# Psi of a graph block from three one-pass products, issued behind the next batch's output product, with edits to the leaf's bisection and to the copies

## The chip, the cores and the metric

One Trainium2 chip, a program on its 8 cores. The 128 batches are split, 16 to each core; the eigenvector part that all batches need is computed whole on every core. The metric is the device time in microseconds (us) of the slowest core. Lower is better.

## The reference, cut to what matters

```python
degv = A.sum(axis=0) + A.sum(axis=1) - jnp.diagonal(A)
...
_, U = jnp.linalg.eigh(Ln)                       # 120 x 120, once
agg = jnp.einsum('vn,bvd->bnd', U, features)     # features: relu(layernorm(x))
h = jax.nn.relu(agg @ W1 + b1)
out = h @ W2 + b2                                # 120 x 512 for each batch
...
g_x = _maxpool2(_pw_conv(x, g_w, g_b)).transpose(0, 2, 1)
theta_x = _pw_conv(x, th_w, th_b).transpose(0, 2, 1)
phi_x = _maxpool2(_pw_conv(x, ph_w, ph_b))       # 128 x 256 after pooling
f = jnp.einsum('blc,bcm->blm', theta_x, phi_x)
f_div_C = jax.nn.softmax(f, axis=-1)
y = jnp.einsum('blm,bmc->blc', f_div_C, g_x).transpose(0, 2, 1)
...
return jnp.einsum('nv,bvd->bnd', U, z) + z       # z = batch norm of y's product, + out
```

`x` inside is `out`. The kernel never forms theta: since theta is linear in `out`, the scores are `out^T Psi` with Psi = (th_w | th_b)^T phi, a 121 x 256 matrix for each batch.

## The kernel before, in words

Each core first turns the adjacency into a tridiagonal matrix by reflections, one step for each column, and finds one eigenvector by bisection, a leaf of 15 rows being solved on the way. Most of that is a serial chain of small VectorE (DVE) instructions, with short products of TensorE (PE) between. `bisect` runs twice: `bisect(1, LEAF, ...)` for the 15 rows of the leaf, where the step loop waits for it, and `bisect(2, N, ...)` for all 120 rows. In it the comparison `below` and the sum `CC` are made over 120 x 10 numbers in both calls; `count_shifts` on PE then adds up `CC`. The layer norm and the first product of all batches (`Y`) run on ScalarE (ACT), GpSimd (POOL) and PE behind this.

Then comes the loop over the 16 batches. Each engine has a `turn(b)` with its own order written out by hand, and engines meet at semaphores only; each engine works its queue in order. Most products are made of halves: a float32 operand is split in an upper part, rounded to the one-pass type, and a lower part, the rest, and three products (upper x upper, lower x upper, upper x lower) are added up in PSUM (`parts`). A plain float32 product, as Psi is here, shows as two matmul records.

One turn b of the loop before, by engine, in the order of the queues:

- PE: `h_of(b+1)`, `phi_g(b)` (six products of 512 columns from `outH`, `outL`), `final_a(b-1)`, `psi_gt(b)` (Psi from `thb` and `phP`, then the g product from `gP`), `out_of(b+1)`, `turn_probs(b-1)` (eight transposes of the normalised probabilities, in two halves), `scores(b)` (twelve products), `final_b(b-1)`.
- DVE: `pool_phi` (`phP`), `sums(b-1)` (`rsum`), `pool_g` (`gP`), `lower_h(b+1)` (`hTL`), `lower_psi_g` (`psiL`, then `gTL`), `keep_out(b+1)` (`outA`, then its upper part `outH`), `lower_probs(b-1)` (`prL`, twice), `scores_max` (`nmax`), `residual(b-1)` (`res`).
- ACT: `stage1(b+1)` (`hTH`, `hT`), `stage1b` (`psiH`, then `gTH`), `stage2(b-1)` (`prH`, twice), `softmax` (four exponentials).
- POOL: `fetch(b+1)` (`yb`), `lower_out(b)` (`outL`), `normalise(b-1)` (`prn`, two halves).
- The queue of SyncE stores each result and loads the next residual; the change leaves it alone.

`scores(b)` waits for `psiL`; `out_of(b+1)` waits for `hTL`; `turn_probs` waits for each half of `prn`. Ahead of the loop POOL runs `fetch(0)`, `lower_out(0)`, `fetch(1)`, `fetch(2)`, and PE's first `phi_g(0)` stands behind `h_of(1)`, which needs `fetch(1)`.

Of the kernel before, what the change touches and what calls it, by code (L numbers as in the profile page):

```python
# [16 lines left out]
F32, F32R = mybir.dt.float32, mybir.dt.float32r  # L17
ACT = mybir.ActivationFunctionType
# [77 lines left out]
def gnn_block(nc, x, adj, W1, b1, W2, b2, g_w, g_b, th_w, th_b, ph_w, ph_b, wo_w, wo_b,  # L96
              bn_gamma, bn_beta, bn_mean, bn_var, consts, out):
    _, at = shape_constants()
    with ExitStack() as ctx:
        def sb(name, *shape):  # L100
            return ctx.enter_context(nc.sbuf_tensor(name, list(shape), F32))
# [4 lines left out]
        def sem(name):  # L106
            return ctx.enter_context(nc.semaphore(name))
# [135 lines left out]
        fwH = sbr("fwH", P, 3, HID)  # L243
        fwL = sbr("fwL", P, 3, HID)
        phP = sb("phP", P, 2, HALF)
        gP = sb("gP", P, 2, HALF)
        nmax = sb("nmax", P, 2, DC)
        ssum = sb("ssum", P, 2, DC)
# [87 lines left out]
        s_psl = sem("psi_lower_ready")  # L336
        s_phmm = sem("phi_product")
        s_ph = sem("phi_pooled")
        s_gmm = sem("g_product")
        s_g = sem("g_pooled")  # L340
        s_psmm = sem("psi_product")
# [81 lines left out]
        def _(dve):  # L423
# [13 lines left out]
            def lower(to, a, up):  # L437
                return TT(to, a, up.bitcast(F32), ALU.subtract)
# [54 lines left out]
            def shifted(q, n, tried):  # L493

                return q[:, 0:n * tried].rearrange("p (i k) -> p i k", k=tried)

            def by_shift(v, n, tried):
                return v.unsqueeze(2).broadcast_to([P, n, tried])

            def by_row(v, n, tried):  # L500
                return v.unsqueeze(1).broadcast_to([P, n, tried])

            def bisect(call, n, a, e, an):
# [54 lines left out]
                ch.link(TS(wk, w, 1.0 / (N * TRIED_FIRST + 1), None, ALU.mult))  # L558
                ch.link(TS(sg[:, 0:TRIED_FIRST], spread, wk, lo, ALU.mult, ALU.add))
                counts(TRIED_FIRST)  # L560
                below = shifted(Qs, N, TRIED_FIRST)
                ch.link(TT(below, by_row(cnt[:, 0:TRIED_FIRST], N, TRIED_FIRST), by_shift(index, N, TRIED_FIRST), ALU.is_le))
                dve.tensor_reduce(CC[:, :], below, AX, ALU.add).then_inc(s_ind, 1)

                dve.wait_ge(s_cs, call)
                ch.link(TT(t1[0:N], bank[2][0:N, 0:1], wk[0:N], ALU.mult))
                ch.mark(TT(lo[0:N], lo[0:N], t1[0:N], ALU.add))
                ch.mark(dve.tensor_copy(w, wk))
                ch.reset()

# [873 lines left out]
            def keep_out(b, par):  # L1444

                dve.wait_ge(s_omm, b + 1)
                if b >= 1:
                    dve.wait_ge(s_ol, b)
                TT(outA[0:N, :], bank[1][0:N, :], b2_all[0:N, :], ALU.add).then_inc(s_o, 1)
                if b >= 2:  # L1450
                    dve.wait_ge(s_fa, b - 1)
                dve.wait_ge(s_o, b + 1)
                upper(outH[0:N1, par, :], outA[0:N1, :]).then_inc(s_oh, 1)
# [3 lines left out]
                dve.wait_ge(s_h, b + 1)  # L1457
                lower(hTL[:, par, :], hT[:, par, :], hTH[:, par, :]).then_inc(s_hl, 1)

            def lower_psi_g(b, par):  # L1460

                dve.wait_ge(s_ps, b + 1)
                lower(psiL[0:N1, par, :], bank[2][0:N1, 0:HALF], psiH[0:N1, par, :]).then_inc(s_psl, 1)
                dve.wait_ge(s_gt, b + 1)
                lower(gTL[:, par, :, :], bank[3][:, 0:2 * N].rearrange("p (m n) -> p m n", m=2),
                      gTH[:, par, :, :]).then_inc(s_gtl, 1)

            def pool_phi(b, par):

                dve.wait_ge(s_phmm, b + 1)  # L1470
                if b >= 2:
                    dve.wait_ge(s_gtmm, b - 1)
                dve.tensor_reduce(phP[:, par, :], bank[2][:, :].rearrange("p (m t) -> p m t", t=2),
                                  AX, ALU.max).then_inc(s_ph, 1)

# [33 lines left out]
            def turn(b, par, more=True):  # L1509
                pool_phi(b, par)  # L1510
                if b >= 1:
                    sums(b - 1, 1 - par)
                pool_g(b, par)
                if more:
                    lower_h(b + 1, 1 - par)
                lower_psi_g(b, par)
                if more:
                    keep_out(b + 1, 1 - par)
                if b >= 1:
                    lower_probs(b - 1, 1 - par)  # L1520
                scores_max(b, par)
                if b >= 1:
                    residual(b - 1, 1 - par)
# [12 lines left out]
        def _(act):  # L1536
# [136 lines left out]
            act.activation(fwH[0:N1, 0:2, :], bank[3][0:N1, 0:2 * HID].rearrange("p (g h) -> p g h", g=2), ACT.Copy)  # L1673
            act.activation(b2_all[:, :], bank[4][:, :], ACT.Copy)
            act.activation(w2H[:, :], w2_sb[:, :], ACT.Copy)

            act.wait_ge(s_bn, 4)
            act.activation(woS[0:N, :], wo_sb[0:N, :], ACT.Copy, scale=bnw[0:N, 1:2])
# [18 lines left out]
                act.activation(hTH[:, par, :], bank[1][:, 0:N], ACT.Relu, bias=b1_col[:, :])  # L1697
                act.activation(hT[:, par, :], bank[1][:, 0:N], ACT.Relu, bias=b1_col[:, :]).then_inc(s_h, 1)

            def stage1b(b, par):  # L1700

                act.wait_ge(s_psmm, b + 1)
                if b >= 2:
                    act.wait_ge(s_fmm, b - 1)
                act.activation(psiH[0:N1, par, :], bank[2][0:N1, 0:HALF], ACT.Copy).then_inc(s_ps, 1)
                act.wait_ge(s_gtmm, b + 1)
                if b >= 2:
                    act.wait_ge(s_fin, b - 1)
                act.activation(gTH[:, par, :, :], bank[3][:, 0:2 * N].rearrange("p (m n) -> p m n", m=2),
                               ACT.Copy).then_inc(s_gt, 1)  # L1710
# [21 lines left out]
            def turn(b, par, more=True):  # L1732
                if more:
                    stage1(b + 1, 1 - par)
                stage1b(b, par)
                if b >= 1:
                    stage2(b - 1, 1 - par)
                softmax(b, par)
# [9 lines left out]
        def _(pool):  # L1748
# [89 lines left out]
            for b in range(2, BATCH):  # L1838
# [10 lines left out]

            pool.wait_ge(s_fp, 2)  # L1850
            pool.tensor_tensor(w2L[:, :], w2_sb[:, :], w2H[:, :].bitcast(F32), ALU.subtract)
            pool.tensor_tensor(fwL[0:N1, 0:2, :], fw[0:N1, 0:2, :], fwH[0:N1, 0:2, :].bitcast(F32),
                               ALU.subtract).then_inc(s_fold, 1)

# [12 lines left out]
            def fetch(b, par):  # L1867

                pool.wait_ge(s_act, b + 1)
                if b >= 2:  # L1870
                    pool.wait_ge(s_hmm, b - 1)
                pool.tensor_copy(yb[0:N, par, :], Y[0:N, b * HID:(b + 1) * HID]).then_inc(s_yb, 1)

            def lower_out(b, par):
# [2 lines left out]
                pool.tensor_tensor(outL[0:N1, par, :], outA[0:N1, :], outH[0:N1, par, :].bitcast(F32),  # L1877
                                   ALU.subtract).then_inc(s_ol, 1)

            fetch(0, 0)  # L1880
            lower_out(0, 0)
            fetch(1, 1)
            fetch(2, 0)
            lower_out(1, 1)
            normalise(0, 0)
            for b in range(2, BATCH - 2):
                fetch(b + 1, (b + 1) % 2)
                lower_out(b, b % 2)
                normalise(b - 1, (b - 1) % 2)
            fetch(BATCH - 1, 1)  # L1890
            for b in (BATCH - 2, BATCH - 1):
                lower_out(b, b % 2)
                normalise(b - 1, (b - 1) % 2)
            normalise(BATCH - 1, 1)

        @block.tensor
        def _(pe):
# [14 lines left out]

                return v.broadcast_to([v.shape[0], n])

            def count_shifts(call):

                pe.wait_ge(s_ind, call)
                mm(bank[2][0:N, 0:1], CC[0:N, :], ones[0:N, 0:1], start=True, stop=True).then_inc(s_cs, 1)

            def leaf_begin():  # L1920

                mm(bank[2][0:1, 0:1], LQ[0:N, N - 1:N], ident[0:N, N - 1:N], start=True, stop=True).then_inc(s_lt, 1)
                pe.wait_ge(s_lt, 2)
                mm(bank[2][:, 16:16 + 2 * LEAF + 1], ones[0:1, :], LR[0:1, :], start=True, stop=True).then_inc(s_lt, 1)
                count_shifts(1)
                pe.wait_ge(s_setv, 4)
                for i in range(3):
                    l_ = pe.transpose(bank[2][0:1, 64 + 16 * i:64 + 16 * i + LEAF], lv[0:LEAF, i:i + 1],
                                      ident[0:LEAF, 0:LEAF])
                l_.then_inc(s_tb, 1)  # L1930
# [93 lines left out]
                last_.then_inc(s_ymm, 1)  # L2024

            reflectors()
            count_shifts(2)

            transposes(0, 0)
            transposes(1, 1)  # L2030
# [91 lines left out]
                mm(bank[2][:, :], wh[1], ol_, start=False, stop=True).then_inc(s_phmm, 1)  # L2122
                mm(bank[3][:, :], wh[0], ol_, start=False, stop=True).then_inc(s_gmm, 1)

            def psi_gt(b, par):

                pe.wait_ge(s_ph, b + 1)
                mm(bank[2][0:N1, 0:HALF], thb[:, :], phP[:, par, :], start=True, stop=True).then_inc(s_psmm, 1)
                pe.wait_ge(s_g, b + 1)
                for m in range(2):  # L2130
                    l_ = mm(bank[3][:, m * N:(m + 1) * N], gP[:, par, m * P:(m + 1) * P], woU[:, :],
                            start=True, stop=True)
                l_.then_inc(s_gtmm, 1)
# [42 lines left out]
            def turn(b, par, more=True):  # L2176
                if more:
                    h_of(b + 1, 1 - par)
                phi_g(b, par)
                if b >= 1:  # L2180
                    final_a(b - 1, 1 - par)
                psi_gt(b, par)
                if more:
                    out_of(b + 1, 1 - par)
                if b >= 1:
                    turn_probs(b - 1, 1 - par)
                scores(b, par)
                if b >= 1:
                    final_b(b - 1, 1 - par)
# [41 lines left out]
```

## Time and profile before

| what | value |
|---|---|
| median of 3 runs | 718.71 us (717.97 to 728.42) |
| the profiled execution | 719.77 us, span of its slowest core (core 6) 717.9 us |
| spans of the eight cores | 714.4 to 717.9 us |
| mean granted TensorE clock of core 6 | 0.927 of 2.4 GHz |
| busy share of the span | DVE 90%, PE 56%, POOL 39%, ACT 34% |

The profile shows one execution, on its slowest core. Matmul ends are modelled, and a matmul that waits behind another in PE's pipeline counts as busy; the starts of successive matmuls say how fast PE goes. A DVE instruction that follows another without a wait is recorded from about 0.08 us before the end of the one ahead. Idle time in square brackets names what ended it.

### The profile page before, as it was taken

What the parts mean: (1) busy time and instruction counts of PE and PEld (TensorE: products, weight loads), DVE (VectorE), ACT (ScalarE), POOL (GpSimd) and SP (SyncE); (2) the same over time, 40 slices, a digit from 0 to 9 for tenths busy, and PEclk for the clock granted to TensorE, in tenths of its full rate; (3) what the DMA queues carried; (4) which work ended last, traced back from release to release, by engine and by line L of the source; (5) the groups of instructions that cost most, each with busy time, mean ns of one, the idle gap of its engine ahead of it and who ended that gap; (6) DMA issues with size and microseconds to landing.
All of it is one profiled execution on the core that took longest, in us unless ns stands there. A gap on an engine that the chain in (4) does not pass through costs nothing.

```text
span 717.9 us, 13945 instructions; the slowest of 8 cores (714.4 to 717.9 us)
## 1 busy us (share of the span) xinstructions
PE 399.5 (56%) x2444; PEld 319.2 (44%) x2444; DVE 646.0 (90%) x4708; ACT 246.9 (34%) x965; POOL 281.4 (39%) x1166
## 2 busy tenths in 40 slices
PE   4992037776665544433323512763000499999995
PEld 3882036665554443322211411551000377887773
DVE  6778999999999999999999899999999578888883
ACT  1220013333333434333332221992000145454542
POOL 1661026666666655555555000332000034444441
PEclk9999999999999999999999999996555589999997
DMA  5000000000000000000000000340000002112121
GB/s 93 1 2 0 0 2 0 3 2 1 2 1 2 3 1 2 1 2 2 1 2 3 0 14 7 90 109 3 0 0 0 0 18 66 56 55 56 56 68 44
DMA packets 9404, 13.87 MB, mean 19 GB/s; under 512 B 2666, under 2 KB 3298, under 8 KB 9315
## 3 DMA queue, kind: packets, MB, share of 16 engines
q1 hardware_dynamic: 9315, 12.97, 6.9%
q14 instruction: 69, 0.57, 0.3%
q8 instruction: 20, 0.33, 0.2%
HBM read 9.03 MB, written 3.93 MB: 18 GB/s over the span
## 4 chain that ended last, share of the span: by engine, by line
DVE 52%; PE 23%; issue 18%; ACT 3%; DMA 2%; POOL 2%; POOLq 0%; DVEq 0%; ACTq 0%; SPq 0%
PE bank L2090 10%; DVE F L1005 3%; DVE yv L972 3%; DVE bank L963 2%; DVE bank L993 2%; DVE bank L956 2%; PE bank L2155 2%; DVE q L1010 2%; DVE lf L794 2%; DMA xin<-in_x_dram 2%; DVE nw L997 2%; DVE qg L1024 2%; DVE k L1019 2%; DVE rv L981 1%; DVE Qs L542 1%
## 5 line engine op out<-in xcount | busy, mean ns | idle before, releaser
L1583 ACT ACTIVATE sq<-bank 119x1 f32<-119x1 f32 (+58 forms) x118 | 19.6, 166 | 255.7 <-PE bank L1958 255.7
L1966 PE MATMUL bank<-F,yv 119*119 119x2 f32 (+58 forms) x236 | 42.9, 250 | 104.1 <-DVE yv L972 102.7
L1966 PEld LDWEIGHTS bank<-F,yv 119*119 119x119 f32 (+58 forms) x236 | 32.6, 192 | 125.2 <-DVE yv L972 125.1
L1938 PE MATMUL bank<-C,F 118*118 118x118 f32 (+58 forms) x236 | 53.5, 322 | 34.3 <-DVE F L1000 32.1
L1777 POOL TENSOR_TENSOR colp<-LQ,RPS 118x1 f32<-118x1 f32 (+58 forms) x117 | 22.0, 188 | 103.9 <-ACT RPS L1545 103.7
L1877 POOL TENSOR_TENSOR outL<-outA,outH 121x512 fp32r<-121x512 f32 x16 | 20.7, 1293 | 99.6 <-DVE outH L435 99.6
L1863 POOL TENSOR_TENSOR prn<-pr,rsum 128x512 f32<-128x512 f32 x32 | 33.2, 1059 | 56.0 <-DVE rsum L1493 56.0
L1938 PEld LDWEIGHTS bank<-C,F 118*118 118x118 f32 (+58 forms) x236 | 32.2, 190 | 44.4 <-DVE F L1000 41.9
L1946 PE MATMUL bank<-C,F 118*118 118x118 f32 (+58 forms) x236 | 51.4, 313 | 0.0
L1962 PE MATMUL bank<-F,LQ 119*119 119x1 f32 (+58 forms) x236 | 40.5, 240 | 0.0
L1971 PE MATMUL bank<-C,cols 118*118 118x1 f32 (+58 forms) x234 | 40.3, 240 | 0.1
L1553 ACT ACTIVATE RXS<-bank,qg 118x118 f32<-118x118 f32 (+58 forms) x118 | 35.6, 302 | 11.4 <-DVE qg L1024 9.8
L1765 POOL TENSOR_TENSOR xsb<-SB,F 119x1 f32<-119x1 f32 (+58 forms) x118 | 21.9, 186 | 42.7 <-DVE SB L978 39.2
L1720 ACT ACTIVATE pr<-bank,nmax 128x256 f32<-128x256 f32 x64 | 29.5, 474 | 25.2 <-DVE nmax L1486 25.2
L1958 PE MATMUL bank<-F 119*119 119x4 f32 (+58 forms) x236 | 36.3, 223 | 2.2 <-DVE F L476 1.0
L1962 PEld LDWEIGHTS bank<-F,LQ 119*119 119x119 f32 (+58 forms) x236 | 37.2, 212 | 0.0
L1958 PEld LDWEIGHTS bank<-F 119*119 119x119 f32 (+58 forms) x236 | 34.7, 199 | 5.5 <-DVE F L476 1.3
L1545 ACT ACTIVATE RPS<-bank,F 118x118 f32<-118x118 f32 (+58 forms) x118 | 36.2, 307 | 1.7 <-PE bank L1938 1.4
L1946 PEld LDWEIGHTS bank<-C,F 118*118 118x118 f32 (+58 forms) x236 | 36.7, 210 | 0.0
L1780 POOL TENSOR_TENSOR LQ<-LQ,RPS 117x117 f32<-117x117 f32 (+58 forms) x118 | 36.1, 306 | 0.3 <-ACT RPS L1545 0.3
L1971 PEld LDWEIGHTS bank<-C,cols 118*118 118x118 f32 (+58 forms) x234 | 36.0, 208 | 0.4
L1789 POOL TENSOR_TENSOR LQ<-LQ,RXS 117x117 f32<-117x117 f32 (+58 forms) x118 | 35.9, 304 | 0.4 <-ACT RXS L1553 0.4
(572 smaller groups left out, 1723.6 us busy)
## 6 DMA issues: line engine op xcount, KB each, us to landing
xin<-in_x_dram SPq DMA_DIRECT2D x16, 240.0 KB, 2.9
xres<-in_x_dram SPq DMA_DIRECT2D x16, 240.0 KB, 3.0
out_dram<-res SPq DMA_DIRECT2D x16, 240.0 KB, 2.5
w_sb<-in_L_gnn_W_dram SPq DMA_DIRECT2D x2, 256.0 KB
C<-consts_dram SPq DMA_DIRECT2D x1, 326.0 KB, 4.3
gwb<-in_L_gnn_g_w_dram SPq DMA_DIRECT2D x1, 60.0 KB
thb<-in_L_gnn_th_w_dram SPq DMA_DIRECT2D x1, 60.0 KB
phb<-in_L_gnn_ph_w_dram SPq DMA_DIRECT2D x1, 60.0 KB
```

The costliest lines, as they stand in the source:

```text
L1545: act.activation(RPS[0:n, k % 2, 0:n], bank[0][0:n, 0:n], ACT.Copy, scale=F[0:n, 3 * k + 3:3 * k + 4]).then_inc(s_rx, 1)
L1553: act.activation(RXS[0:n, k % 2, 0:n], RX[k % 2][0:n, 0:n], ACT.Copy, scale=qg[0:n, k:k + 1]).then_inc(s_rx, 1)
L1780: pool.tensor_tensor(A1[r, r], A1[r, r], RPS[r, par, r], ALU.subtract).then_inc(s_Aq, 1)
L1789: pool.tensor_tensor(A1[r, r], A1[r, r], RXS[r, par, r], ALU.subtract).then_inc(s_A, 1)
L1863: pool.tensor_tensor(prn[:, half_, :], pr[:, half_, :], rsum[:, par, half_].unsqueeze(2).broadcast_to([P, DC // 2, HALF]), ALU.mult).then_ ...
L1938: mm(bank[0][0:n, 0:n], spread(F[0:n, 3 * k + 4:3 * k + 5], n), ident[0:n, 0:n], start=True, stop=True).then_inc(s_row, 1)
L1946: mm(RX[k % 2][0:n, 0:n], spread(F[0:n, 3 * k + 3:3 * k + 4], n), ident[0:n, 0:n], start=True, stop=True).then_inc(s_xrow, 1)
L1958: mm(bank[3][0:m, 0:4], spread(x_k, m), F[0:m, 3 * k:3 * k + 4], start=True, stop=True).then_inc(s_dx, 1)
L1962: mm(bank[7][0:m, 0:1], LQ[0:m, 0:m], x_k, start=True, stop=True).then_inc(s_ax, 1)
L1966: mm(bank[4][0:m, k:k + 129:128], spread(yv[0:m, k:k + 1], m), F[0:m, 3 * k + 2:3 * k + 4], start=True, stop=True).then_inc(s_dy, 1)
L1971: mm(bank[5][0:m, k:k + 1], spread(cols[0:m, k:k + 1] if k >= 1 else LQ[0:m, m - 1:m], m), ident[0:m, m - 1:m], start=True, stop=True).the ...
L2090: l_ = mm(to, a[p], b[q], start=start and i == 0, stop=stop and i == 2)
```

## The change

Psi is made of three one-pass products from halves of theta's weights (`thH`, `thL`) and of the pooled phi (`phH`, `phL`). ACT makes `phH` (new `upper_phi`), POOL `phL` (new `lower_phi`, between `lower_out` and `normalise`). On PE the g product now comes first (`gt`), then `out_of(b+1)`, then Psi (`psi`). ACT writes `gTH` ahead of `psiH`; on DVE `lower_psi` moves behind `keep_out(b+1)`. `thH` and `thL` are made once, ahead of the loop. POOL's `fetch(1)` moves ahead of `lower_out(0)`. In `bisect` the comparison, its sum and the small updates run over `n` rows, so over 15 in the leaf's call.

```diff
-                below = shifted(Qs, N, TRIED_FIRST)
-                ch.link(TT(below, by_row(cnt[:, 0:TRIED_FIRST], N, TRIED_FIRST), by_shift(index, N, TRIED_FIRST), ALU.is_le))
-                dve.tensor_reduce(CC[:, :], below, AX, ALU.add).then_inc(s_ind, 1)
+                below = shifted(Qs, n, TRIED_FIRST)
+                ch.link(TT(below, by_row(cnt[:, 0:TRIED_FIRST], n, TRIED_FIRST), by_shift(index[:, 0:n], n, TRIED_FIRST), ALU.is_le))
+                dve.tensor_reduce(CC[:, 0:n], below, AX, ALU.add).then_inc(s_ind, 1)
...
-                mm(bank[2][0:N, 0:1], CC[0:N, :], ones[0:N, 0:1], start=True, stop=True).then_inc(s_cs, 1)
+                mm(bank[2][0:n, 0:1], CC[0:N, 0:n], ones[0:N, 0:1], start=True, stop=True).then_inc(s_cs, 1)
...
 DVE, pool_phi:
                 if b >= 2:
-                    dve.wait_ge(s_gtmm, b - 1)
+                    dve.wait_ge(s_psmm, b - 1)
 DVE, turn:
                 if more:
                     lower_h(b + 1, 1 - par)
-                lower_psi_g(b, par)
+                lower_g(b, par)
                 if more:
                     keep_out(b + 1, 1 - par)
+                lower_psi(b, par)
...
 ACT:
+            act.activation(thH[:, :], thb[:, :], ACT.Copy)
...
+            def upper_phi(b, par):
+                act.wait_ge(s_ph, b + 1)
+                if b >= 2:
+                    act.wait_ge(s_psmm, b - 1)
+                act.activation(phH[:, par, :], phP[:, par, :], ACT.Copy).then_inc(s_phh, 1)
...
-                stage1b(b, par)
+                upper_phi(b, par)
+                upper_g(b, par)
+                upper_psi(b, par)
...
 POOL:
+            pool.tensor_tensor(thL[:, :], thb[:, :], thH[:, :].bitcast(F32), ALU.subtract)
...
+            def lower_phi(b, par):
+                pool.wait_ge(s_phh, b + 1)
+                if b >= 2:
+                    pool.wait_ge(s_psmm, b - 1)
+                pool.tensor_tensor(phL[:, par, :], phP[:, par, :], phH[:, par, :].bitcast(F32),
+                                   ALU.subtract).then_inc(s_phl, 1)
             fetch(0, 0)
+            fetch(1, 1)
             lower_out(0, 0)
-            fetch(1, 1)
+            lower_phi(0, 0)
             fetch(2, 0)
             lower_out(1, 1)
+            lower_phi(1, 1)
             normalise(0, 0)
             for b in range(2, BATCH - 2):
                 fetch(b + 1, (b + 1) % 2)
                 lower_out(b, b % 2)
+                lower_phi(b, b % 2)
                 normalise(b - 1, (b - 1) % 2)
...
 PE:
-            def psi_gt(b, par):
-                pe.wait_ge(s_ph, b + 1)
-                mm(bank[2][0:N1, 0:HALF], thb[:, :], phP[:, par, :], start=True, stop=True).then_inc(s_psmm, 1)
+            def psi(b, par):
+                pe.wait_ge(s_phh, b + 1)
+                mm(bank[2][0:N1, 0:HALF], thH[:, :], phH[:, par, :], start=True, stop=False)
+                mm(bank[2][0:N1, 0:HALF], thL[:, :], phH[:, par, :], start=False, stop=False)
+                pe.wait_ge(s_phl, b + 1)
+                mm(bank[2][0:N1, 0:HALF], thH[:, :], phL[:, par, :], start=False, stop=True).then_inc(s_psmm, 1)
+            def gt(b, par):
                 pe.wait_ge(s_g, b + 1)
...
-                psi_gt(b, par)
+                gt(b, par)
                 if more:
                     out_of(b + 1, 1 - par)
+                psi(b, par)
                 if b >= 1:
                     turn_probs(b - 1, 1 - par)
```

## Rows read from the trace of the kernel before

**Rows 1.** The page: busy tenths of VectorE (DVE) in 40 equal slices.
```profile
DVE  6778999999999999999999899999999578888883
```

**Rows 2.** Stretches: length, busy us by engine, granted clock.
```profile
300.00:320.00 20.00, 8.02 (x84) 6.02 (x83) 19.90 (x213) 7.40 (x36) 11.04 (x61) 1.00 0.01 2
...
578.00:580.00 2.00, 2.00 (x12) 1.79 (x12) 1.50 (x3) 1.24 (x1) 0.00 (x0) 0.69 0.00 0
600.00:698.00 98.00, 98.00 (x546) 77.75 (x546) 83.85 (x154) 49.99 (x163) 43.07 (x47) 1.00 0.21 60
```

**Rows 3.** The chain of waits over one turn: start us, length us, what.
```profile
622.88 0.24 PE bank L2117
...
624.99 0.54 PE bank L2128 x2
...
627.12 0.87 PE bank L2155 x8
...
631.20 0.24 PE bank L2117
```

**Rows 4.** The same turn on DVE: start us, length us, instruction.
```profile
624.09 0.69 DVE L1473 TENSOR_REDUCE phP<-bank 128x256 f32<-128x512 f32 x1 [0.69 <-PE bank L2122]
...
625.36 0.77 DVE L438 TENSOR_TENSOR hTL<-hT,hTH 128x120 fp32r<-128x120 f32 x1
626.04 0.41 DVE L438 TENSOR_TENSOR psiL<-bank,psiH 121x256 fp32r<-121x256 f32 x1
...
627.16 0.69 DVE L1449 TENSOR_TENSOR outA<-bank,b_all 120x512 f32<-120x512 f32 x1
627.96 0.43 DVE L435 CAST outH<-outA 121x512 fp32r<-121x512 f32 x1
```

**Rows 5.** The same turn, weight loads of TensorE, waits in brackets.
```profile
625.49 0.52 PEld L2131 LDWEIGHTS bank<-woU,gP 128*128 128x128 f32 x4 [0.38 <-DVE gP L1479]
626.17 0.18 PEld L2090 LDWEIGHTS bank<-w2H,hTH 128*120 128x120 f32 x1 [0.16 <-DVE hTL L438]
...
627.73 0.19 PEld L2090 LDWEIGHTS bank<-psiH,outH 121*128 121x128 f32 x1
```

**Rows 6.** The same turn on POOL.
```profile
624.94 2.08 POOL L1863 TENSOR_TENSOR prn<-pr,rsum 128x512 f32<-128x512 f32 x2 [3.48 <-DVE rsum L1493]
```

**Rows 7.** Instructions by line and shape: busy us, mean ns, idle before.
```profile
L1705 ACT ACTIVATE psiH<-bank 121x256 fp32r<-121x256 f32 x16 | 6.2, 387 | 16.6 <-PE bank L2128 16.6
...
L1675 ACT ACTIVATE w2H<-w_sb 128x512 fp32r<-128x512 f32 x1 | 0.6, 642 | 0.0
...
L1852 POOL TENSOR_TENSOR fwL<-fw,fwH 121x256 fp32r<-121x256 f32 x1 | 0.7, 717 | 0.0
```

**Rows 8.** The end of the leaf bisection's first count, by time.
```profile
67.63 0.42 DVE L554 TENSOR_REDUCE cnt<-Qs 128x10 f32<-128x150 f32 x1
68.08 1.41 DVE L562 TENSOR_TENSOR Qs<-cnt,C 128x1200 f32<-128x1200 f32 x1
69.53 1.40 DVE L563 TENSOR_REDUCE CC<-Qs 128x120 f32<-128x1200 f32 x1
...
70.98 0.56 PE L1918 MATMUL bank<-C,CC 120*120 120x1 f32 x2 [11.68 <-DVE CC L563]
```

**Rows 9.** Turn 0, all engines, in order of time.
```profile
570.16 1.26 POOL L1877 TENSOR_TENSOR outL<-outA,outH 121x512 fp32r<-121x512 f32 x1 [74.13 <-DVE outH L435]
...
571.80 0.75 PE L2099 MATMUL bank<-U,yb 120*128 120x120 f32 x2 [2.92 <-POOL yb L1872]
...
574.74 0.69 DVE L1473 TENSOR_REDUCE phP<-bank 128x256 f32<-128x512 f32 x1 [4.66 <-PE bank L2122]
...
575.94 0.27 DVE L438 TENSOR_TENSOR hTL<-hT,hTH 128x120 fp32r<-128x120 f32 x1
...
578.61 0.41 PE L2090 MATMUL bank<-psiH,outH 121*128 121x256 f32 x1
```

**Rows 10.** The last turn, weight loads of the second transposes.
```profile
701.59 0.42 PEld L2155 LDWEIGHTS bank<-C,prn 128*128 128x128 f32 x4 [0.52 <-POOL prn L1863]
```

More of the change, by code:

```diff
@@ L245, in gnn_block @@
         phP = sb("phP", P, 2, HALF)
+        phH = sbr("phH", P, 2, HALF)
+        phL = sbr("phL", P, 2, HALF)
+        thH = sbr("thH", P, N1)
+        thL = sbr("thL", P, N1)
         gP = sb("gP", P, 2, HALF)
@@ L338, in gnn_block @@
         s_ph = sem("phi_pooled")
+        s_phh = sem("phi_upper_ready")
+        s_phl = sem("phi_lower_ready")
         s_gmm = sem("g_product")
@@ L560, in bisect @@
                 counts(TRIED_FIRST)
-                below = shifted(Qs, N, TRIED_FIRST)
-                ch.link(TT(below, by_row(cnt[:, 0:TRIED_FIRST], N, TRIED_FIRST), by_shift(index, N, TRIED_FIRST), ALU.is_le))
-                dve.tensor_reduce(CC[:, :], below, AX, ALU.add).then_inc(s_ind, 1)
+                below = shifted(Qs, n, TRIED_FIRST)
+                ch.link(TT(below, by_row(cnt[:, 0:TRIED_FIRST], n, TRIED_FIRST), by_shift(index[:, 0:n], n, TRIED_FIRST), ALU.is_le))
+                dve.tensor_reduce(CC[:, 0:n], below, AX, ALU.add).then_inc(s_ind, 1)
                 dve.wait_ge(s_cs, call)
-                ch.link(TT(t1[0:N], bank[2][0:N, 0:1], wk[0:N], ALU.mult))
-                ch.mark(TT(lo[0:N], lo[0:N], t1[0:N], ALU.add))
+                ch.link(TT(t1[0:n], bank[2][0:n, 0:1], wk[0:n], ALU.mult))
+                ch.mark(TT(lo[0:n], lo[0:n], t1[0:n], ALU.add))
                 ch.mark(dve.tensor_copy(w, wk))
@@ L1458, in lower_h, with lower_psi, lower_g @@
                 lower(hTL[:, par, :], hT[:, par, :], hTH[:, par, :]).then_inc(s_hl, 1)
-            def lower_psi_g(b, par):
+            def lower_psi(b, par):
                 dve.wait_ge(s_ps, b + 1)
                 lower(psiL[0:N1, par, :], bank[2][0:N1, 0:HALF], psiH[0:N1, par, :]).then_inc(s_psl, 1)
+            def lower_g(b, par):
                 dve.wait_ge(s_gt, b + 1)
@@ L1698, in stage1, with upper_psi @@
                 act.activation(hT[:, par, :], bank[1][:, 0:N], ACT.Relu, bias=b1_col[:, :]).then_inc(s_h, 1)
-            def stage1b(b, par):
+            def upper_phi(b, par):
[3 more added lines that the diff above has]
+                act.activation(phH[:, par, :], phP[:, par, :], ACT.Copy).then_inc(s_phh, 1)
+            def upper_psi(b, par):
                 act.wait_ge(s_psmm, b + 1)
@@ L1705, in stage1b, with upper_g @@
                 act.activation(psiH[0:N1, par, :], bank[2][0:N1, 0:HALF], ACT.Copy).then_inc(s_ps, 1)
+            def upper_g(b, par):
                 act.wait_ge(s_gtmm, b + 1)
@@ L1892, in _ @@
                 lower_out(b, b % 2)
+                lower_phi(b, b % 2)
                 normalise(b - 1, (b - 1) % 2)
@@ L1913, in spread, with count_shifts @@
                 return v.broadcast_to([v.shape[0], n])
-            def count_shifts(call):
+            def count_shifts(call, n):
                 pe.wait_ge(s_ind, call)
-                mm(bank[2][0:N, 0:1], CC[0:N, :], ones[0:N, 0:1], start=True, stop=True).then_inc(s_cs, 1)
+                mm(bank[2][0:n, 0:1], CC[0:N, 0:n], ones[0:N, 0:1], start=True, stop=True).then_inc(s_cs, 1)
             def leaf_begin():
@@ L1924, in leaf_begin @@
                 mm(bank[2][:, 16:16 + 2 * LEAF + 1], ones[0:1, :], LR[0:1, :], start=True, stop=True).then_inc(s_lt, 1)
-                count_shifts(1)
+                count_shifts(1, LEAF)
                 pe.wait_ge(s_setv, 4)
@@ L2026, in _ @@
             reflectors()
-            count_shifts(2)
+            count_shifts(2, N)
             transposes(0, 0)
```

## The prediction, made before the change was run

> **What bounds the kernel now.** I began with the page's slices [rows 1]: VectorE is busy at 8 or 9 tenths from the second to the thirty-second slice, then 5 to 8. The first four fifths are the eigenvector part, a serial chain on DVE; the batch loop is the last fifth. The stretches come next [rows 2]: from 600 to 698 us TensorE counts as busy for 98.00 of 98 us at the full granted clock. That looks like a loop in which every PE nanosecond counts, and it invites the reading that a cheaper Psi makes the turn shorter. The chain of waits [rows 3] seems to say the same, since it stays on PE: a turn is 631.20 - 622.88 = 8.32 us, of which Psi has 0.54. But busy counts a matmul that waits in the pipeline, so I read the turn once more engine by engine [rows 4 to 6]. There PE is seen to wait in a few places, each time for DVE: for `gP` ahead of the g product (its loads were idle 0.38 us until `gP`), and for `hTL` ahead of the output product (0.16 us) [rows 5]. So the turn is a ring through both engines: phi's product, `phP`, `gP`, `hTL`, output product, and from there PE's own queue: transposes, scores, final product, next phi. Psi and `psiL` (626.04 to 626.45) lie in the shadow of `gP` and `hTL`; `psiL` is ready 1.28 us before the scores' first load at 627.73 [rows 4, 5]. This slack is what the change spends.
>
> **The steady turn.** I walk the turn with the durations of before; all times are in its frame.
>
> Up to the output product nothing is gained. The g product loses Psi ahead of it, but it began when `gP` was ready, not when PE was free [rows 5], so it begins at 625.49 again. The 0.54 us of Psi turn into a wait of PE for `gP`.
>
> The new copies: `phH` starts behind `phP` (624.09 + 0.69 = 624.78, then about 0.04 to be noticed, as with the load that follows `hTL` by 0.04). Its price is not in the trace. A copy of 512 columns from SBUF took 0.642, one of 256 from PSUM 0.387 [rows 7]; between half of the first (0.32) and the whole of it I take 0.43, near the row of the same size. So it ends near 625.25. For POOL to notice I take 0.07, between the 0.04 just used and the 0.11 from `outA`'s end (627.85) to `outH` [rows 4]. Then `lower_phi`, a subtraction as large as `fwL`'s 0.717 [rows 7], runs from 625.32 to 626.04. It is queued ahead of `normalise`, which started at 624.94 and took 2.08 [rows 6]; `prn` is now ready near 626.04 + 2.08 = 628.12, not 627.02. The fetch and `lower_out` behind it have over a microsecond to spare.
>
> `hTL` took 0.77 here, and 0.27 in turn 0, where POOL was idle [rows 4, 9]. It ended at 626.13, that is 0.15 after the first half of `prn` (624.94 + 1.04 = 625.98) [rows 4, 6]: it stood until POOL's instruction was through. With `lower_phi` in that place it ends at 626.04 + 0.15 = 626.19, later by 0.06.
>
> The Trainium skill ("SBUF — State Buffer", section "Who interferes with whom") has the rule for this: a DVE instruction with two SBUF inputs and a GpSimd instruction that reads SBUF exclude each other, and whichever was issued first goes first. The trace agrees, with 0.77 against 0.27. The page counts a cast among those that can be shut out too, which no row of before shows for `outH`; what that would do is in the second rival.
>
> The output product therefore starts 0.06 late at most, and `outA` (627.16) and `outH` (627.96, ending at 628.39) follow as before [rows 4]. Now comes the step that decides. PE issues Psi right behind the output product: three products of 256 columns, each half of the 0.24 us of a 512-column one [rows 3], 0.36 in all, from about 626.96 on (626.17 and three of 0.24, with a little to start); their result is there near 627.5 by my estimate, and `psiH` (0.387 [rows 7]) near 627.9. By then DVE is inside `keep_out`, and `lower_psi` is queued behind it. `psiL` took 0.41, having begun 0.09 before `hTL` ended [rows 4], so it ends 0.32 after `outH`: 628.71. The scores' load follows 0.05 later, at 628.76, where it stood at 627.73: 1.03 late, and 1.09 with the 0.06 of `hTL`. I take 1.07.
>
> What else could be late: the transposes' second half needs `prn` at 628.12 and half of 0.87 [rows 3], so it is done near 628.6. That hides behind `psiL`, by only 0.2. Once the scores are late, `prL`, `nmax`, the exponentials and `res` all move by as much or less, and the next phi by 1.07. The period becomes 8.32 + 1.07 = 9.39. Turns 1 to 14 have this form: 14 x 1.07 = 15.0 us (14.4 to 15.4).
>
> **The ends of the loop.** The last turn has no `keep_out`. There the transposes' second half already waited 0.52 us for `prn` [rows 10]; `prn` is pushed back by `phH` and `lower_phi`, as above by 1.1, and nothing covers it: +1.05.
>
> In turn 0 `h_of(1)` waited until POOL had finished `outL` and then fetched `yb` (571.80, idle 2.92) [rows 9]. With `fetch(1)` moved ahead, phi's first product can go when `outH` is ready, near 570.2, instead of some 0.4 after 571.80: 2.0 early, and `phP` at 572.7 instead of 574.74 [rows 9]. Then the ring of the steady turn applies, with products at half the clock: `gP` near 574.0, g product to 574.8, output product to 576.2 and its `keep_out` to 577.6, `psiL` to 577.9, scores at 578.0 instead of 578.61 [rows 9]. Of the 2.0 some 0.6 is left. But the granted clock rose only between 578 and 580 (mean 0.69) [rows 2], after an unbroken run of products; the changed turn has two more pauses, and if the clock stays at half through these scores and the next phi, that costs up to 1.8 us: 0.12 more for each of the twelve scores is 1.4, and the phi products behind them add the rest. From -0.6 to +1.2 I take +0.3.
>
> **The leaf.** The comparison took 1.41 and its sum 1.40 us over 1200 numbers, with PE idle 11.68 us until they were done [rows 8]: nothing else runs, so the saving is whole. Over 150 numbers I put each between an eighth (0.18) and the 0.42 of a sum over 150 [rows 8], at 0.3: -2.2 (-2.0 to -2.4). The second bisection keeps its size. `thH` and `thL` are made long before the loop, with POOL idle for 74.13 us until turn 0 [rows 9]: nothing; without that cover they would cost under 1 us, once.
>
> **The sum.** 15.0 + 1.05 + 0.3 - 2.2 = +14.15. The profiled execution took 719.77, so 733.9; against the median of 718.71, which is 1.06 lower, 732.9.
>
> **Rivals.**
> 1. Not slower: TensorE's own work is the bound, as its busy time says. Then Psi falls from 0.54 to 0.36, 16 x 0.18 = 2.9 us, turn 0 keeps its 2.0 and the leaf its 2.2: 718.7 - 7.1 = 711.6. It decides if `psiL` is ready by about 628.0; for that `keep_out` would have to end 0.7 us earlier. For it speaks the chain of waits, which never leaves PE; against it the waits for `gP` and `hTL`. Chance 0.04.
> 2. Slower still: `hTL` gets ahead of `lower_phi`. They meet within 0.1 us: `hTL` is recorded from 625.36, `lower_phi` from 625.32 by my estimate of `phH`. Then `hTL` ends near 625.63, the output product gains 0.1, but `lower_phi` ends near 626.3 and `prn` near 628.4. The transposes are then through at 628.4 + 0.05 + 0.44 = 628.87: 1.14 a turn. If `outH` too stands until `prn` is done, as `hTL` did, it ends near 628.7 and the scores start at 629.05: 1.32 a turn. 14 x 1.14 to 1.32 = 16.0 to 18.5, in all +15.1 to +17.6: 733.8 to 736.3. By the skill's rule on casts it is the upper end. Chance 0.37.
> 3. A part of the delay is absorbed, 0.8 us a turn at a place I don't see: about 729. Chance 0.05.
>
> **How the numbers follow.** My forecast has a chance of 0.52, the rivals 0.04, 0.37 and 0.05; 0.02 is left for the clock falling in the loop, which 8.02 busy us in 20 at the full clock [rows 2] make unlikely, since the new pauses sum to some 1.2 of 9.4 us. The forecast's own ends are 731.3 (1.03 a turn, turn 0 at -0.6) and 734.4. The range takes in most of it and of the second rival: 729.5 to 736.5. A measurement tells about 2% from no change, here 733.1. Four tenths of the forecast and nine tenths of the second rival lie above it, with the clock: 0.57 slower; faster by 2% is nearly out: 0.02; within: 0.41.
>
> **What would show it.** In the changed profile: a period near 9.4; PE's loads of `woU` idle some 0.65 until `gP`; the scores' first load idle until `psiL`, with `psiL` directly behind `outH`; the transposes' second half idle until `prn`; `lower_phi` near 0.72 between `phP` and `prn`; two DVE rows of about 0.3 in the leaf. If the scores don't wait for `psiL`, the sum is wrong; if `hTL` falls to 0.27, the second rival holds.

## The result, and the profile after

The changed kernel took 733.65 us (median of 4 runs, 733.37 to 734.05), the kernel before 718.57 beside it: a ratio of 1.0213, 95% interval 1.0193 to 1.0233. It is slower, by about as much as the 2% that a measurement tells from no change; the interval reaches to either side of 2%. One of the four executions of the kernel before (728.42) was in a slower state of the chip and is not in the ratio. The forecast was 732.9.

The profiled execution has a span of 731.7 us on its slowest core (core 4), 13.8 more than before. The starts of `phP` cut the loop into turns, and show where the 13.8 us lie:

| stretch | before | after | difference |
|---|---|---|---|
| start to `phP` of turn 0 | 574.74 | 570.11 | -4.63 |
| turn 0 (to `phP` of turn 1) | 7.22 | 10.46 | +3.24 |
| turn 1 | 8.90 | 9.35 | +0.45 |
| turns 2 to 13, twelve turns | 99.70 | 112.65 | +12.95 (1.08 each) |
| turn 14 | 8.08 | 9.03 | +0.95 |
| turn 15 and the end | 19.26 | 20.10 | +0.84 |

On the medians the difference is 15.1 us; the profiled execution of the kernel before, with 719.77, was 1.2 above its median.

One steady turn of the kernel after, all engines in order of time (start us, length us, engine, line, instruction; idle time before it in brackets). It answers to [rows 4 to 6].

```profile
627.47 0.69 DVE L1482 TENSOR_REDUCE phP<-bank 128x256 f32<-128x512 f32 x1 [0.69 <-PE bank L2158]
...
628.17 0.66 DVE L1488 TENSOR_REDUCE gP<-bank 128x256 f32<-128x512 f32 x1
628.20 0.42 ACT L1716 ACTIVATE phH<-phP 128x256 fp32r<-128x256 f32 x1 [0.25 <-DVE phP L1482]
628.69 0.72 POOL L1909 TENSOR_TENSOR phL<-phP,phH 128x256 fp32r<-128x256 f32 x1 [4.74 <-ACT phH L1716]
628.74 0.81 DVE L444 TENSOR_TENSOR hTL<-hT,hTH 128x120 fp32r<-128x120 f32 x1
628.88 0.52 PEld L2173 LDWEIGHTS bank<-woU,gP 128*128 128x128 f32 x4 [0.96 <-DVE gP L1488]
...
629.37 2.08 POOL L1887 TENSOR_TENSOR prn<-pr,rsum 128x512 f32<-128x512 f32 x2
629.60 0.18 PEld L2126 LDWEIGHTS bank<-w2H,hTH 128*120 128x120 f32 x1 [0.20 <-DVE hTL L444]
...
630.60 0.69 DVE L1455 TENSOR_TENSOR outA<-bank,b_all 120x512 f32<-120x512 f32 x1 [0.17 <-PE bank L2126]
...
630.96 0.38 ACT L1723 ACTIVATE psiH<-bank 121x256 fp32r<-121x256 f32 x1 [0.96 <-PE bank L2167]
631.39 0.57 DVE L441 CAST outH<-outA 121x512 fp32r<-121x512 f32 x1
631.40 0.29 POOL L1896 COPY yb<-Y 120x128 f32<-120x128 f32 x1
...
631.50 0.42 PEld L2197 LDWEIGHTS bank<-C,prn 128*128 128x128 f32 x4 [0.39 <-POOL prn L1887]
631.88 0.41 DVE L444 TENSOR_TENSOR psiL<-bank,psiH 121x256 fp32r<-121x256 f32 x1
...
632.35 0.19 PEld L2126 LDWEIGHTS bank<-psiH,outH 121*128 121x128 f32 x1 [0.43 <-DVE psiL L444]
...
633.77 0.18 PEld L2126 LDWEIGHTS bank<-prH,gTH 128*120 128x120 f32 x1
...
636.87 0.69 DVE L1482 TENSOR_REDUCE phP<-bank 128x256 f32<-128x512 f32 x1 [0.69 <-PE bank L2158]
```

A turn is now 636.87 - 627.47 = 9.40 us, against 8.32. The reader sees the forecast's ring: the g product's loads stand 0.96 us until `gP`, now that Psi no longer fills that time; `phL` holds POOL from 628.69, `hTL` is through 0.14 after `phL`, and `prn` is ready at 631.45; the second half of the transposes stands 0.39 us for it; `psiH` is ready at 631.34 but `psiL` comes directly behind `outH`; and the scores' first load stands 0.43 us for `psiL`. Counted from `phP`, the scores start at 4.88 us (632.35 - 627.47), against 3.64 before [rows 4, 5]: 1.24 later.

`outH` took 0.57 us, not 0.43. It began 0.06 before `prn` ended, but by the rows what held it was the POOL instruction behind `prn`, the fetch that copies `yb`: `outH` ended at 631.96, 0.27 after `yb` (631.69). Two other turns tell the two apart. In turn 1 `outH` began 0.51 before the end of `prn`, took 0.79, and `yb` was the one that stood, with 0.49. In turn 14 `outH` again began 0.05 before the end of `prn`, no fetch is left to follow, and it took 0.43 (same view, turn 1 and turn 14):

```profile
582.70 2.04 POOL L1887 TENSOR_TENSOR prn<-pr,rsum 128x512 f32<-128x512 f32 x2
...
584.23 0.79 DVE L441 CAST outH<-outA 121x512 fp32r<-121x512 f32 x1
584.68 0.49 POOL L1896 COPY yb<-Y 120x128 f32<-120x128 f32 x1
...
704.47 2.08 POOL L1887 TENSOR_TENSOR prn<-pr,rsum 128x512 f32<-128x512 f32 x2
...
706.50 0.43 DVE L441 CAST outH<-outA 121x512 fp32r<-121x512 f32 x1
```

The Trainium skill ("SBUF — State Buffer", "Who interferes with whom") counts a cast among the DVE instructions that a GpSimd instruction can shut out. The trace now agrees, with 0.57 beside `yb`, 0.79 beside `prn`, and 0.43 in all turns of before, where POOL was idle meanwhile.

The chain of waits of the same turn tells another story (start us, length us, what):

```profile
628.69 0.11 POOL phL L1909
628.80 0.57 issue
629.37 2.08 POOL prn L1887 x2
631.45 0.24 POOL yb L1896
...
632.04 1.29 POOL outL L1901
633.33 4.72 issue
```

It runs through POOL alone, `prn`, `yb` and `outL` with "issue" between (time in which an engine waits for nothing that the profile shows), as if POOL had become the bound. POOL is idle for nearly 5 us of each turn; the chain only follows the last releaser that it can name. Experiments have to say what binds.

Stretches (length, busy us of PE, PEld, DVE, ACT, POOL, granted clock), as in [rows 2]:

```profile
578.00:580.00 2.00, 2.00 (x9) 1.76 (x8) 1.29 (x2) 0.79 (x3) 0.00 (x0) 0.54 0.00 0
...
600.00:698.00 98.00, 88.48 (x489) 68.78 (x488) 76.84 (x138) 48.30 (x154) 46.04 (x55) 1.00 0.19 55
```

TensorE's busy time from 600 to 698 fell from 98.00 to 88.48 us, and its clock stayed at the full 1.00: no loss from the clock in the steady turns. In turn 0 of the core shown the clock was still at the lower of its two levels, 1.2 GHz, when the scores ran (`phP`, then the first of the scores' products):

```profile
570.11 0.69 DVE L1482 TENSOR_REDUCE phP<-bank 128x256 f32<-128x512 f32 x1 [2.60 <-PE bank L2158]
...
575.51 0.58 PE L2126 MATMUL bank<-psiH,outH 121*128 121x256 f32 x1 [0.94 <-DVE psiL L444]
...
576.11 0.41 PE L2126 MATMUL bank<-psiL,outH 121*128 121x256 f32 x1
...
576.32 0.41 PE L2126 MATMUL bank<-psiH,outH 121*128 121x256 f32 x1
```

The scores' products follow one another at 0.21 us, where 0.12 is the pace at the full clock; the stretch from 578 to 580 us was still granted 0.54. So the lead of 4.6 us at `phP` of turn 0 shrank to 1.4 at `phP` of turn 1.

The other cores of the same two executions show that this clock is not the change's doing alone (when the granted clock reached 1.00, read in stretches of half a us; lengths of the turns in us):

| cores | full clock from | turn 0 | turn 1 |
|---|---|---|---|
| before, core 6 (shown above) | 579.3 | 7.22 | 8.90 |
| before, the other seven | 574.4 to 576.0 | 5.91 to 6.06 | 8.61 to 8.70 |
| after, cores 2, 3, 4 (shown above) and 6 | 579.4 to 579.8 | 10.41 to 10.66 | 9.29 to 9.41 |
| after, cores 0, 1, 5, 7 | 574.2 to 574.5 | 8.51 to 8.52 | 10.06 to 10.07 |

Cores 0, 1, 5 and 7 of the changed kernel run the same program, and their scores stand just as long for `psiL` (0.93 to 0.94 us), but the clock was up before them. What turn 0 gains there, turn 1 mostly loses.

The leaf, as in [rows 8], after:

```profile
68.09 0.32 DVE L568 TENSOR_TENSOR Qs<-cnt,C 128x150 f32<-128x150 f32 x1
68.44 0.31 DVE L569 TENSOR_REDUCE CC<-Qs 128x15 f32<-128x150 f32 x1
...
68.80 0.21 PE L1954 MATMUL bank<-C,CC 120*15 120x1 f32 x2 [9.49 <-DVE CC L569]
```

1.41, 1.40 and 0.56 us became 0.32, 0.31 and 0.21. The last turn's second transposes, as in [rows 10]:

```profile
715.59 0.42 PEld L2197 LDWEIGHTS bank<-C,prn 128*128 128x128 f32 x4 [0.52 <-POOL prn L1887]
```

They stand 0.52 us for `prn`, as before, but 4.0 us after `phP` instead of 2.95.

### The profile page after: what moved, and what is told of

Read it like the earlier page. It is cut to its first block, busy times and chain, and to the rows that moved or that the text cites. A ratio compares the mean times of both kernels' runs of the same rounds, so it can differ in the third digit from the quotient of the medians.

```text
span 731.7 us, 14039 instructions; the slowest of 8 cores (729.8 to 731.7 us)
## 1 busy us (share of the span) xinstructions
PE 401.4 (55%) x2460; PEld 320.1 (44%) x2460; DVE 646.8 (88%) x4708; ACT 253.0 (35%) x982; POOL 291.3 (40%) x1183
## 3 DMA queue, kind: packets, MB, share of 16 engines
HBM read 9.03 MB, written 3.93 MB: 18 GB/s over the span
## 4 chain that ended last, share of the span: by engine, by line
DVE 66%; issue 18%; POOL 8%; PE 7%; ACT 1%; POOLq 0%; DVEq 0%; ACTq 0%
POOL prn L1887 4%; DVE F L1011 3%; DVE yv L978 3%; DVE rq L541 3%; POOL outL L1901 3%; DVE Qs L548 3%; DVE Qs L552 3%; DVE bank L969 2%; DVE rq L546 2%; DVE bank L999 2%; DVE bank L962 2%; DVE lf L800 2%; DVE q L1016 2%; DVE nw L1003 2%; DVE qg L1030 2%
## 5 line engine op out<-in xcount | busy, mean ns | idle before, releaser
L1909 POOL TENSOR_TENSOR phL<-phP,phH 128x256 fp32r<-128x256 f32 x16 | 11.7, 731 | 74.2 <-ACT phH L1716 74.2
```

## The experiments

Times are medians; ratios are against the kernel before on the same chip. A turn is the mean of turns 2 to 13 of the profiled execution.

**1. The place alone.**

```diff
 PE turn, from the kernel before:
-                psi_gt(b, par)
+                gt(b, par)
                 if more:
                     out_of(b + 1, 1 - par)
+                psi(b, par)      # one float32 product, thb and phP
 DVE turn:
-                lower_psi_g(b, par)
+                lower_g(b, par)
                 if more:
                     keep_out(b + 1, 1 - par)
+                lower_psi(b, par)
```

> The kernel before with the new places alone: Psi stays one float32 product, but stands behind the next output product on TensorE, gTH ahead of psiH on ACT, and psiL behind keep_out on DVE. No halves, no new copies, nothing more on POOL, no leaf or fetch edit. Theory 1 (the place decides: psiL behind outH): prn and outH are as before, so psiL ends 0.32 us after outH, the scores start 1.03 later and 0.17 of that comes back because the final product no longer waits for prL: a turn of 9.17 us; with turn 0 at +1.5 to +2.5 and the last turn at 0, about 731 us (729 to 733). Theory 2 (the work on POOL decides: lower_phi ahead of prn, and outH standing for it): a turn of 8.3 to 8.5 us, 719 to 721 us.

Measured: 734.73 us, ratio 1.0216 (1.0201 to 1.0231); a turn of 9.20 us. One steady turn of it, all engines:

```profile
622.06 0.69 DVE L1476 TENSOR_REDUCE phP<-bank 128x256 f32<-128x512 f32 x1 [0.69 <-PE bank L2130]
...
622.91 2.08 POOL L1871 TENSOR_TENSOR prn<-pr,rsum 128x512 f32<-128x512 f32 x2 [4.39 <-DVE rsum L1496]
...
625.93 0.43 DVE L435 CAST outH<-outA 121x512 fp32r<-121x512 f32 x1
626.27 0.42 DVE L438 TENSOR_TENSOR psiL<-bank,psiH 121x256 fp32r<-121x256 f32 x1
...
626.75 0.19 PEld L2098 LDWEIGHTS bank<-psiH,outH 121*128 121x128 f32 x1 [0.58 <-DVE psiL L438]
...
628.15 0.18 PEld L2098 LDWEIGHTS bank<-prH,gTH 128*120 128x120 f32 x1
```

`prn` is ready at 624.99, almost a microsecond before `outH` starts, `outH` takes 0.43, and the scores still stand 0.58 for a `psiL` that comes behind `outH`. So the place by itself costs 0.89 a turn, with nothing added on POOL; "place" means TensorE's and DVE's order together. The turn came out as theory 1 has it; the total is 1.7 us above its range. Turn 0 took 10.32 us instead of 7.22 on the core shown (its scores, too, run at 0.21 us each), and turn 1 9.54 instead of 8.90; besides, the range was put lower than its own terms, which add up to 733 (14 turns of 0.86 and 2 us more than 719.2).

**2. The halves alone.**

```diff
 PE turn, from the changed kernel:
                 gt(b, par)
+                psi(b, par)
                 if more:
                     out_of(b + 1, 1 - par)
-                psi(b, par)
 DVE turn:
                 lower_g(b, par)
+                lower_psi(b, par)
                 if more:
                     keep_out(b + 1, 1 - par)
-                lower_psi(b, par)
```

> The changed kernel with the places taken back: Psi's three products stand between the g product and the next output product, and psiL ahead of keep_out; phH, phL and the leaf and fetch edits stay. Theory 1 in its plain form (the place alone decides): a turn of 8.3 to 8.5 us, about 717 us. Theory 2 (POOL alone decides): 9.3 to 9.4, as in the changed kernel, 733 us. Theory 3 (two delays side by side, each hidden under the other): psiL is early, but the transposes wait for prn until 628.17 in the frame of before and the scores start 0.9 late, less 0.17 given back: a turn of 9.0 to 9.1, about 727 us (725 to 729).

Measured: 728.14 us, ratio 1.0124 (1.0109 to 1.0139); a turn of 9.08. Of one steady turn:

```profile
625.82 0.72 POOL L1909 TENSOR_TENSOR phL<-phP,phH 128x256 fp32r<-128x256 f32 x1 [4.42 <-ACT phH L1716]
...
626.50 2.08 POOL L1887 TENSOR_TENSOR prn<-pr,rsum 128x512 f32<-128x512 f32 x2
...
627.52 0.42 DVE L444 TENSOR_TENSOR psiL<-bank,psiH 121x256 fp32r<-121x256 f32 x1
...
628.63 0.42 PEld L2197 LDWEIGHTS bank<-C,prn 128*128 128x128 f32 x4 [0.52 <-POOL prn L1887]
...
628.64 0.45 DVE L441 CAST outH<-outA 121x512 fp32r<-121x512 f32 x1
629.02 0.19 PEld L2126 LDWEIGHTS bank<-psiH,outH 121*128 121x128 f32 x1
```

`psiL` is done at 627.94, over a microsecond before the scores' first load at 629.02. They wait for the transposes, whose second half stands 0.52 us for `prn`, and `prn` is late because `phL` is ahead of it. POOL's new work by itself costs 0.77 a turn.

**3. The changed kernel without `phL`.**

```diff
 POOL:
-                lower_phi(b, b % 2)
 PE psi (the product before it closes the sum):
-                pe.wait_ge(s_phl, b + 1)
-                mm(bank[2][0:N1, 0:HALF], thH[:, :], phL[:, par, :], start=False, stop=True).then_inc(s_psmm, 1)
```

> The changed kernel without phL: lower_phi and the third Psi product are left out, so Psi lacks the lower half of the pooled phi; all places are the changed ones. Theory 1 and 3: prn is as early as before, outH takes 0.43 again, the scores still wait for psiL: a turn of 9.15 to 9.2 us instead of 9.39, and the last turn loses its 0.8: about 730 us (729 to 731). Theory 2 (POOL decides): 8.3 to 8.5 a turn, 717 to 719 us.

Measured: 730.28 us, ratio 1.0154 (1.0139 to 1.0169); a turn of 9.20.

```profile
627.51 2.08 POOL L1887 TENSOR_TENSOR prn<-pr,rsum 128x512 f32<-128x512 f32 x2 [4.38 <-DVE rsum L1502]
...
630.52 0.43 DVE L441 CAST outH<-outA 121x512 fp32r<-121x512 f32 x1
...
630.86 0.42 DVE L444 TENSOR_TENSOR psiL<-bank,psiH 121x256 fp32r<-121x256 f32 x1
...
631.34 0.19 PEld L2122 LDWEIGHTS bank<-psiH,outH 121*128 121x128 f32 x1 [0.78 <-DVE psiL L444]
```

With `prn` early again, `outH` is back at 0.43, and the turn is that of experiment 1 to the hundredth. Theory 2, which is what the chain of waits suggests, falls.

**4. Both undone.**

```diff
 from the changed kernel: the edits of experiments 2 and 3 together
```

> The changed kernel with both undone: no phL (left out, as is its product) and Psi's two products between the g product and the next output product, psiL ahead of keep_out; phH and the leaf and fetch edits stay. Theory 1 and 3: the turn falls back to 8.3 to 8.45 us (two products of 0.12 stand ahead of the output product, partly while it waits for hTL anyway): 715 to 718 us. If something else in the change costs (the copy phH on ACT, the other order of gTH and psiH): over 8.6 a turn, over 720 us.

Measured: 715.84 us, ratio 0.9953 (0.9936 to 0.9970); a turn of 8.31, that of before. `phH` on ACT and the new order of `gTH` and `psiH` are free. With the two causes apart at 0.89 and 0.77 and together at 1.08, not 1.66, the first covers most of the second: theory 3.

**5. `psiL` first on DVE.**

```diff
 DVE turn, from the changed kernel:
                 lower_g(b, par)
+                lower_psi(b, par)
                 if more:
                     keep_out(b + 1, 1 - par)
-                lower_psi(b, par)
```

> The changed kernel with psiL ahead of keep_out on DVE again; TensorE's order, the halves and the rest as changed. If the queue place on DVE by itself were the cause: the turn falls to 8.4 to 8.6 us, about 721 us. By the ring with two delays side by side: psiL is ready 0.5 us earlier, but the transposes still wait for prn, and outH and with it prL come later by the time that DVE now waits for psiH; the final product waits for prL: a turn of 9.2 to 9.3 us, 731 us (730 to 733).

Measured: 731.86 us, ratio 1.0182 (1.0166 to 1.0197); a turn of 9.25. The DVE queue's order is worth 0.14 a turn only, as expected: `psiL` is ready at 631.37 (4.33 us after `phP`, against 4.82), but the scores' first load then follows the transposes at 631.46, and their second half still stands 0.38 us for `prn`. DVE waits 0.95 us for `psiH`, and all of `keep_out` and `prL` behind it, so that the final product's first load comes 1.75 us after the scores' first, against 1.42. The 0.14 holds beside a late `prn`; what DVE's order alone is worth without `phL` was not run.

**6. A cheaper Psi in the old place.**

```diff
 PE psi_gt, from the kernel before:
-                mm(bank[2][0:N1, 0:HALF], thb[:, :], phP[:, par, :], start=True, stop=True).then_inc(s_psmm, 1)
+                mm(bank[2][0:N1, 0:HALF // 2], thb[:, :], phP[:, par, 0:HALF // 2], start=True, stop=True).then_inc(s_psmm, 1)
```

> The kernel before with Psi's float32 product over 128 of its 256 columns; the other columns of Psi are left out (they hold what phi's product left there). Theory: Psi lies in the shadow of gP, so its price on TensorE is not on the path: the turn stays 8.31 us and the time that of the kernel before, within 0.3%. Rival 1 of the prediction (TensorE's own work is the bound): 0.27 us less in each of 16 turns, -4.3 us (-0.6%).

Measured: 719.75 us beside 719.04, ratio 1.0007 (0.9997 to 1.0016); a turn of 8.31 on core 4 of the profiled execution, whose clock stayed at 1.00. (On its slowest core, 3, the granted clock fell to a mean of 0.81, between the two levels, from 656 us on, with TensorE as busy as before; a turn there took 9.00.) Half of Psi's product is left out and nothing is gained: it lay in the shadow of `gP`, and rival 1 is out.

**7 to 9. The leaf, the fetch, and both**, each from the kernel before.

```diff
 7 and 9:
-                below = shifted(Qs, N, TRIED_FIRST)
+                below = shifted(Qs, n, TRIED_FIRST)
...
 8 and 9:
             fetch(0, 0)
+            fetch(1, 1)
             lower_out(0, 0)
-            fetch(1, 1)
```

> The kernel before with the leaf's edits alone (comparison, sum and count over 15 rows in the first bisection). Theory: the step loop waits for it, so all of it comes off the end: two DVE instructions of 1.4 us become 0.32 and 0.31, the count's product 0.35 shorter: -2.5 us. Rival: a part is hidden behind work on PE or POOL: -1 us or less.

> The kernel before with POOL's fetch(1) ahead of lower_out(0) and nothing else. Theory: phi's first product of turn 0 starts 2.0 us earlier, but the earlier products run at the lower granted clock, so half is given back until turn 1: -1.1 us (-2.1 to -0.5). Rival: the exponentials of turn 0 set the end of the first turns, so nothing is left: 0.

> The kernel before with the leaf's edits and fetch(1) moved, no edit to Psi: the sum of the two, -3.6 us (-4.6 to -3.0). If the place of Psi were a gain in itself, this kernel would not be faster than the changed one.

Measured beside 718.69: the leaf 716.44, ratio 0.9963 (0.9951 to 0.9976); the fetch 716.80, ratio 0.9971 (0.9960 to 0.9982), nearer the better end of what was expected; both 714.40, ratio 0.9937 (0.9925 to 0.9950). These parts of the change are gains, and they add up.

**10. A version that beats both kernels.**

```diff
 PE turn, from experiment 9:
-                if more:
-                    h_of(b + 1, 1 - par)
                 phi_g(b, par)
...
                 scores(b, par)
+                if b + 2 < BATCH:
+                    h_of(b + 2, par)
                 if b >= 1:
                     final_b(b - 1, 1 - par)
```

> The leaf and fetch edits as above, and on TensorE the first small product of the next batch but one (h_of(b+2)) moved ahead of the final product, where TensorE waits about 0.17 us for prL in the kernel before. Theory (the ring is read rightly): the wait is covered by 0.14 to 0.22 us of that product: a turn of 8.16 instead of 8.31, -2 us on top: -5.5 us. Rival: the ring closes over DVE (prL, nmax, res) and the turn stays 8.31: -3.6 us.

Measured: 712.13 us, ratio 0.9907 (0.9893 to 0.9921); a turn of 8.15. The loads at the end of a turn: first, of the kernel before, the final product's first, then, of this one, the scores' last, `h_of`, and the final product's first.

```profile
629.32 0.18 PEld L2090 LDWEIGHTS bank<-prH,gTH 128*120 128x120 f32 x1
...
631.53 0.19 PEld L2090 LDWEIGHTS bank<-psiL,outH 121*128 121x128 f32 x1
...
631.65 0.31 PEld L2099 LDWEIGHTS bank<-U,yb 120*128 120x128 f32 x2
...
631.87 0.18 PEld L2090 LDWEIGHTS bank<-prH,gTH 128*120 128x120 f32 x1
```

The final product's first load now follows `h_of`, where before TensorE had stood for `prL`: there it came 0.29 us after the scores' last load (629.03), while those follow one another at 0.12, and 0.12 after the first half of `prL` was done (629.20).

## Why the prediction was right, and where it was not, point by point

- **What bounds the loop: right.** Psi's price on TensorE was not on the path (experiment 6), and the ring through DVE was (experiments 1 to 4). One wait of TensorE for DVE was not seen, that of the final product for `prL` (experiment 10).
- **The wait for `gP`:** its sign was "some 0.65", and it is 0.96. The loads of Psi had themselves stood 0.29 us for `phP`, and with Psi gone from there that time counts too. It costs nothing.
- **The place of Psi (1.03 to 1.07 a turn): the mechanism was right, its term was put together wrongly.** Two steps failed. "`outA` and `outH` follow as before": the scores came 1.24 late, not 1.07, because `outH` stood 0.14 behind the fetch of `yb`, which comes directly behind a late `prn`. The prediction had let the fetch pass, as having over a microsecond to spare. And everything behind the scores was to move "by as much or less", the next phi by all of it: in the kernel before, the final product waits for `prL`; with the scores late that wait is gone. From the scores' first load to the final product's is 1.59 us before (627.73 to 629.32) and 1.42 after (632.35 to 633.77), and in experiment 10 covering the same wait gave 0.16 a turn. 1.24 less 0.17 is 1.07, where 1.08 was measured: by luck the two misses nearly cancel.
- **`prn` as the second limit: right.** It was put 0.2 behind `psiL`; alone it costs 0.77 a turn (experiment 2), and the two overlap. Experiment 3 shows what it adds to the first: 9.39 - 9.20 = 0.19.
- **The second rival's question, who goes first:** `phL` started at 628.69, `hTL` is recorded from 628.74 and was through 0.14 after `phL`; POOL went first by 0.05, as forecast, in all of turns 2 to 14 (`hTL` took 0.81 in each). In turns 0 and 1 `hTL` got ahead (0.27 in both); in turn 0 it was `phL` that took longer, 0.84. The rival's other half, `outH` behind `prn`, happened in turn 1 only; in the steady turns `outH` stood behind `yb`, at a smaller price.
- **Turns 1 to 14: 14.35 against 15.0.** Turn 1 lost 0.45 only on the cores shown, and 1.4 on those with an early clock (8.61 to 8.70 before, 10.06 after). Turn 14 lost 0.95; no `yb` is behind `prn` there.
- **Turn 0 with the earlier fetch:** the scores came 0.5 us early, as worked out (575.51, against 578.61 - 2.56 by the leaf), but then ran at half the pace. Net of the leaf +1.17 at `phP` of turn 1 (-1.39 + 2.56), near the upper bound of 1.2, where I took +0.3. In experiment 8 the same fetch without the new place was a gain of 1.9. I mis-sized that term. On the cores with an early clock in both kernels, from `outA` of turn 0 to `phP` of turn 1 is 12.27 us against 11.73 (core 0): +0.54, followed by the larger loss in turn 1. Net of the leaf, turns 0 and 1 together lost 1.6 on the cores shown and 2.0 on those; the forecast had 0.3 + 1.07.
- **The leaf: -2.56** at `outA` of turn 0 (568.92 to 566.36), a little over the -2.4 of the range's end: the count's product became 0.35 shorter, which I left out. **The last turn: +0.84** against +1.05.
- Together: 13.8 us on the profile and 15.1 on the medians, 14.15 forecast. That the sum came so near is in part luck, since its terms missed on both sides.

What stays open: why the granted clock rises when it does in turn 0. It is not settled by the order of the work or by the pause ahead of the scores: in one execution of the changed kernel it rose near 574.3 on four cores and near 579.6 on the other four, and in experiment 6, with Psi in its old place, it rose at 579 to 581 on seven of eight.

## What to carry to other kernels

A product that lies in the shadow of another engine's work gains nothing by becoming cheaper; before making it cheaper or moving it, find what would come last in its place, and walk every queue behind the wait, down to the small copy that follows a late instruction. Where two delays run side by side, undoing either shows little (here 0.19 and 0.31 of 1.08 us), so undo both, and each alone, before naming a cause. And a change of several parts is worth splitting: the two small edits here were a gain of 0.6%, hidden under a loss of 2.7% (733.65 against 714.40 without the edits to Psi).

## What the runs showed of the hardware that was not expected

- A DVE cast from SBUF to SBUF stood while a POOL instruction ran: 0.43 us by itself, 0.57 beside a copy of 0.29 that began 0.01 after it, 0.79 beside a multiplication. In turn 1 the cast had come first, and POOL's copy took 0.49 instead of 0.29.
- The chain of waits laid the steady turns at POOL, which was not the bound: without POOL's new instruction the turn stayed at 9.20 of 9.39 us.
- The granted clock does not rise at the same moment on the eight cores of one execution: in turn 0 of the changed kernel near 574.3 us on four cores and near 579.6 on four, with the scores' products at 0.12 and at 0.21 us each.
